# One-hots of low digits as eight column comparisons in the placing stage of a graph attention kernel

### Which function is being tuned?

```python
x = x + gnn(layernorm(x), edge_index, edge_attr, Wqkv, ...)

def gnn(x, edge_index, edge_attr, ...):
    s, t = edge_index
    qe = q[s] * SCALE + (edge_attr @ Wq_rpe + bq_rpe)
    ke = k[t]         + (edge_attr @ Wk_rpe + bk_rpe)
    compat = einsum('ehd,ehd->eh', qe, ke)
    attn = segment_softmax(compat, s, n)        # over the edges of one source node
    return segment_sum(v[t] * attn[..., None], s, n)
```

### What was edited?

A float32 copy of the low digits, `low_f`, is made after the tally loop of the first stage. In `one_hots`, eight `tensor_scalar` comparisons, each of the 128-wide float32 row of numbers with one column of `low_f` as scalar, write the eight bfloat16 one-hot tiles that one `tensor_tensor` of 128 x 1024 elements wrote. The one-hots of high digits stay as they are.

```diff
+        low_f = sb("low_f", [EP, EC])
...
+                nc.vector.tensor_copy(low_f[:], low_i[:])
                 nc.vector.tensor_copy(src_f[:], src_i[:])
                 nc.vector.tensor_scalar(whole_b[:], high_b[:], float(BN), None, ALU.mult)
...
                 dve.wait_ge(low_transposed, n)
                 dve.wait_ge(tallies_ready, n)
-                nc.vector.tensor_tensor(low_hot[:, u], iota_b[0:EP, None, 0:BN].broadcast_to([EP, HALF, BN]),
-                                        low_b[:, columns(n)].unsqueeze(2).broadcast_to([EP, HALF, BN]), ALU.is_equal)
+                for k in range(HALF):
+                    nc.vector.tensor_scalar(low_hot[:, u, k], c["iota"][0:EP, 0:BN], low_f[:, bass.ds(n * HALF + k, 1)], None, ALU.is_equal)
                 nc.vector.tensor_tensor(high_hot[:, u], iota_b[0:EP, None, 0:NB].broadcast_to([EP, HALF, NB]),
                                         high_b[:, columns(n)].unsqueeze(2).broadcast_to([EP, HALF, NB]), ALU.is_equal).then_inc(onehots, 1)
```

More of the change, by code:

```diff
@@ L322, in _, with place_edges @@
                 last.then_inc(buckets_ready, 1)
-        place_edges(nc, c, ps, src_f, low_b, high_b, whole_b, iota_b, ident_b, dst_i, attr_sb, base, wqkv_sb, bqkv_sb, Wk, bk, Wq, bq, edges_in, nodes_in, prefilled, records, kv_rows)
-def place_edges(nc, c, ps, src_f, low_b, high_b, whole_b, iota_b, ident_b, dst_i, attr_sb, base, wqkv_sb, bqkv_sb, Wk, bk, Wq, bq, edges_in, nodes_in, prefilled, records, kv_rows):
+        place_edges(nc, c, ps, src_f, low_f, low_b, high_b, whole_b, iota_b, ident_b, dst_i, attr_sb, base, wqkv_sb, bqkv_sb, Wk, bk, Wq, bq, edges_in, nodes_in, prefilled, records, kv_rows)
+def place_edges(nc, c, ps, src_f, low_f, low_b, high_b, whole_b, iota_b, ident_b, dst_i, attr_sb, base, wqkv_sb, bqkv_sb, Wk, bk, Wq, bq, edges_in, nodes_in, prefilled, records, kv_rows):
     with ExitStack() as ctx:
```

### What does the profiler show before the change?

The page is one execution under the profiler, slowest core; times in us unless marked ns, Lnnn a source line. Parts: engine busy times, 40 slices in busy tenths (PEclk is TensorE's granted clock), DMA queues, the critical chain, the costliest instruction groups (busy, mean ns, idle before and its releaser), DMA issues. The chain is left out here.

```text
span 1486.1 us, 32202 instructions
## 1 busy us (share of the span) xinstructions
PE 1243.7 (84%) x8383; PEld 957.2 (64%) x8384; DVE 1061.2 (71%) x2962; ACT 681.7 (46%) x1738; POOL 873.5 (59%) x858
## 2 busy tenths in 40 slices
PE   6377787877788776389999999999999988489997
PEld 5365666666567655266776777677777765367776
DVE  9465665666556655258788778778788877788993
ACT  0032222222222222377777777777787763233332
POOL 0067777777777777577777777777777761000000
PEclk9975555555555565589999999999999998699999
DMA  9301110111011101555655665665665673401002
GB/s 209 96 25 34 35 35 28 34 35 34 28 34 34 35 28 35 137 162 159 169 157 163 171 164 158 172 170 152 171 171 152 170 123 40 150 5 41 0 0 87
DMA packets 120858, 141.04 MB, mean 95 GB/s; under 512 B 77350, under 2 KB 97910, under 8 KB 120566
## 3 DMA queue, kind: packets, MB, share of 16 engines
q0 software_dynamic: 41216, 100.18, 24.7%
q1 hardware_dynamic: 75870, 36.36, 9.9%
q10 hardware_dynamic: 3736, 4.06, 1.0%
HBM read 117.05 MB, written 23.43 MB: 95 GB/s over the span
## 5 line engine op out<-in xcount | busy, mean ns | idle before, releaser
L827 POOL DMA_INDIRECT kv<-kv_rows,rec x448 | 476.1, 1063 | 158.0 <-issue 137.0
L436 POOL DMA_INDIRECT edge_records<-record,slot x392 | 394.2, 1006 | 136.2 <-issue 128.6
L1091 PE MATMUL ps_z<-weighted,onehot 128*128 128x272 f32 x896 | 240.5, 407 | 0.5 <-DVE weighted L1057 0.5
L1091 PEld LDWEIGHTS ps_z<-weighted,onehot 128*128 128x128 f32 x896 | 161.5, 193 | 32.5 <-issue 4.0
L629 PEld LDWEIGHTS ps_a<-running,low_rows 128*128 128x128 f32 x784 | 148.0, 286 | 33.6 <-issue 33.6
L629 PE MATMUL ps_a<-running,low_rows 128*128 128x25 f32 x784 | 145.9, 345 | 9.5 <-issue 9.4
L854 ACT ACTIVATE distance<-iota_row,rec 128x128 f32<-128x128 f32 x448 | 142.1, 396 | 0.0
L1057 DVE TENSOR_TENSOR weighted<-kv,weights 128x1024 f32<-128x1024 f32 x112 | 136.3, 1217 | 3.9 <-ACT weights L895 3.9
L619 PE MATMUL ps_a<-ident_bf,low_b 128*128 128x128 bf16 x392 | 93.7, 286 | 48.8 <-DVE same_before L541 48.8
L1169 PE MATMUL ps_q<-q_sb,node_rows 128*128 x1344 | 134.2, 223 | 0.0
L1134 PE MATMUL ps_k<-kv,ident 128*128 128x512 f32 x224 | 126.5, 648 | 0.0
(11 more groups left out here) (224 smaller groups left out, 2315.9 us busy)
## 6 DMA issues: line engine op xcount, KB each, us to landing
rec<-edge_records SPq DMA_DIRECT2D x28, 480.0 KB, 5.5
kv<-kv_rows,rec POOLq DMA_INDIRECT x448, 3.2
edge_records<-record,slot POOLq DMA_INDIRECT x392, 2.2
kv_rows<-kv_out SPq DMA_DIRECT2D x25, 192.0 KB
x_sb<-in_x_dram ACTq DMA_DIRECT2D x1, 3072.0 KB
attr_sb<-in_edge_attr_dram SPq DMA_DIRECT2D x1, 2646.0 KB
x_again<-in_x_dram SPq DMA_DIRECT2D x4, 640.0 KB, 4.5
out_dram<-x_again SPq DMA_DIRECT2D x4, 640.0 KB
```

The source lines that it names most:

```text
L436: nc.gpsimd.indirect_dma_start(out=records, out_offset=bass.IndirectOffsetOnAxis(ap=slot[:, u, k:k + 1], axis=0), in_=record[:, u, k, :], ...
L827: nc.gpsimd.indirect_dma_start(out=kv[:, u, t, :], out_offset=None, in_=kv_rows, in_offset=bass.IndirectOffsetOnAxis(ap=rec[:, u, t, DST:D ...
L1091: last = nc.tensor.matmul(P_z[2 * (bz % 2) + k][0:BN, 0:ACCW], onehot[:, pz, bz * BATCH + 2 * k + t], weighted[:, bz % 2, 2 * k + t].rearr ...
```

### How long did it take before?

| | before |
|---|---|
| median of 3 runs | 1491.67 us |
| profiled execution, its own time | 1488.14 us |
| profiled execution, span | 1486.1 us |
| PE busy | 1243.7 us (84%) |
| DVE busy | 1061.2 us (71%), 2962 instructions |
| ACT busy | 681.7 us (46%) |
| POOL busy | 873.5 us (59%), 858 instructions |
| mean granted TensorE clock | 0.823 |

### What was expected?

The prediction took GpSimd's scatters to bound the placing stage. From 1491.7 us it took 11 us of scatter excess, added 2 us given back and 0.5 us at the start: about 1483 us, 1475 to 1493 in 8 cases of 10.

### Did it help?

The kernel needs nearly the same time, 0.31% more.

The changed kernel takes 1496.48 us (median of 19 runs, 1491.56 to 1500.11) against 1491.67 us before (19 runs, 1485.52 to 1493.58). The ratio is 1.0031, with a 95% interval of 1.0020 to 1.0041: slower by about 4.6 us.

| profiled execution, us | before | after |
|---|---|---|
| first scatter starts (placing) | 78.15 | 79.67 |
| last scatter starts (placing) | 597.10 | 590.48 |
| first gather starts (attention) | 609.46 | 602.78 |
| reading of `x` for the feed-forward stage starts | 1268.45 | 1278.49 |
| end | 1486.1 | 1495.2 |

What follows compares the result with a forecast made beforehand.

Steps and rivals of the forecast that it cites:

- The placing stage is bound by GpSimd's scatters, not by VectorE: Placing stage: 392 scatters take 394.2 us, nearly all idle time before them is their own, VectorE's time is largely slack.
- the scatters' own gap of 0.30 us: Placing stage, GpSimd: 128.6 of 136.2 us idle time before scatters was taken as their issue gap of 0.30 us.
- The comparisons' price: Placing stage, VectorE: eight 128-element comparisons at 0.13 to 0.20 us each, 1.1 to 1.6 us a group, replace one of 1.23.
- The gain comes through GpSimd: Placing stage: scatters lose some 11 us of excess from the long comparison; short comparisons give back perhaps 2 us.
- VectorE's slack: Placing stage: up to 0.4 us more a group on VectorE is absorbed, but for about 0.5 us once at the start.
- The sum, 1491.7 - 11 + 2 + 0.5: Whole kernel: time before, less 11 us scatter excess, plus 2 us given back and 0.5 us at the start, about 1483 us.
- The rival, a faster mode of the eight comparisons: Placing stage: comparisons hold a scatter back to back, 49 groups times 0.8 us, about 1530 us; slower at all: chance 0.10.

### Why was the prediction wrong?

Forecast were 1483 us, a range of 1475 to 1493 and 0.74 for faster. Measured were 1496.48 us.

**The main cause of the loss, which no step of the prediction had.** The 50 instructions that the change adds to VectorE's program move the loop of the attention stage, which stands behind them and is itself untouched, to a place where its passes have to wait for their instructions. In the profiled execution seven passes each begin with a pause of VectorE of about 3 us, followed by a second one of 1.1 us, with no engine waited for, and 35 packets of instructions, 0.29 MB, are read in them where the kernel before reads none. Attention takes 675.7 us in place of 659.0. The proof is in three runs: the kernel before with 50 idle instructions added ahead of the loop, and nothing else, shows the same pauses and the same 53 packets in all and is slower by the ratio 1.0078 (11 us); with 110 of them it has no such pause, 19 packets and a ratio of 1.0017; and the changed kernel with 60 more idle instructions loses pauses and packets (19 are left) and takes 1482.65 us, a ratio of 0.9942. From 1.0031 to 0.9942 is 0.9%, about 13 us: the price of the loop's place. Over the seven passes it is 15.1 us in the changed kernel and 11.0 us in the kernel before with 50 idle instructions; the granted clock was 0.98 in the first and 1.00 in the second, so TensorE's clock, which fell to 0.50 for some 6 us in one of its passes and for less time in later ones, is a part of the loss in the first and not its cause. The Trainium skill (Runtime: NRT & Kernel Launch, Instruction fetch mechanics) says that instructions are held in two pages, and that a branch taken to a target outside them stalls until the page is fetched; the trace agrees as far as it reaches, with pauses once a pass and about 40 KB read for each. The exact places at which the pauses begin and end were not measured here, nor why there is a second pause.

**"The placing stage is bound by GpSimd's scatters, not by VectorE": held.** VectorE became slower there by 0.43 us a group (1.66 us for the eight comparisons, 1.23 for the one), 21 us in all, and the last scatter still started 6.6 us earlier. One row was read too smoothly: of the 128.6 us of idle time called the scatters' own gap of 0.30 us, 10.5 us are the wait before the first of them.

**The comparisons' price, estimated at 1.1 to 1.6 us a group: slightly low.** It was 1.66 us, 0.21 us for each as they overlap, where 0.13 to 0.20 us were taken. A comparison with a column as scalar took 293 ns for 128 elements, not the 217 ns of the row with a constant; the other row, 412 ns for 256 elements with column scalars, was the better guide.

**"The gain comes through GpSimd": held, and so did its size.** A scatter of 0.96 us that starts within the long comparison, with its two inputs in SBUF, had taken up to 1.85 us (46 of them, 1.11 to 1.85 us). The forecast took off 11 us and gave back 2, 9 in all; the scatters' time fell by 10.7 us, and with the comparison as eight short tensor by tensor ones by 6.7 us. The Trainium skill (SBUF — State Buffer, Who interferes with whom) says that a VectorE instruction with two SBUF inputs contends with a GpSimd instruction that reads SBUF; the 1.85 us agree. Not all of the 10.7 us arrived: the first scatter started 1.5 us later, where 0.5 was forecast, and the idle time before the others grew by 2.6 us (the longest wait for a slot from 2.5 to 3.9 us), so the last scatter was 6.6 us early. VectorE's slack was not quite as large as was thought. With 60 more idle instructions the changed kernel came nearer, 9.6 us early, so a part of what was missing is not the comparisons' price; which part was not shown.

**The sum, 1491.7 - 11 + 2 + 0.5: the step that failed.** It priced the stage that the diff touches and put every other stage at nothing, without a reason given; attention took 16.7 us more. With attention's loop 60 places further on, without pauses, the same change gave 1482.65 us, against 1492.49 us of the old comparisons with the loop at that place: 9.8 us gained, where 8.5 were forecast. That the 1482.65 is the forecast 1483 itself is in part chance, since 110 idle instructions alone made the kernel before 2.5 us slower, and it doesn't mend the forecast, since the kernel as changed is slower.

**The rival, a faster mode of the eight comparisons that starves GpSimd to about 1530 us: not seen.** Scatters became shorter, and at 293 ns for 128 elements these comparisons were slower than the 217 ns of the row with a constant, not faster.

### What carries over to other kernels?

Before pricing a change to code that is unrolled ahead of a long loop, count the instructions that it adds on that engine: a loop that is not touched can slow down for where it now stands, here by 11 to 13 us for 50 instructions. The sign is "issue" idle time of one engine once a pass, with more instruction packets in the page's queue table; the test is a run with idle instructions added, where the engine has time to spare, and if the pauses go the change must be judged with them gone. And where GpSimd's indirect DMAs bound a stage, a long VectorE instruction with two SBUF inputs costs them time even while VectorE itself has slack; here cutting it short gave back 6.7 us of the scatters' time, and one input in place of two some 4 us more.

### What did the runs show of the hardware?

- Instruction reading is visible. With VectorE's loop of 310 instructions where it stood before, or 109 or 110 places later, its passes ran without pauses, and seven middle ones took 463.5 to 463.7 us and read no packet on the instruction queue q14 (four kernels). With the loop 50 places later, in two kernels with different comparisons, seven passes began with a pause of VectorE of some 3 us and another of about 1 us and read 35 packets of 8 KB, and the same passes took 474.6 and 478.7 us.
- A one-element memset took 59 ns, and 110 of them in a row 2.6 us in all, in 16 us of VectorE's idle time; the place to which they moved the loop mattered far more.
- A comparison of 128 elements took 293 ns from float32 with a column's scalar and 288 ns from bfloat16 with a tensor as second input: the forms cost nearly the same.
- A scatter of 0.96 us that started 0.21, 0.42 and 0.89 us into a comparison of 1.23 us with two inputs in SBUF took 1.85, 1.64 and 1.16 us: longer by what was left of the comparison, less about 0.13 us.
